# Own terms, queries, relations and lags rearranged in a graph network kernel

## What was changed

The own term of each convolution is made one pass earlier by `RootRows`: that of the first in the sorting pass, scattered with the residual rows in place of the normalised ones; that of the second in the first convolution, stored as a table of its own. The convolutions then only load and add it (`OwnRows`). Relations 0 to 3 are scaled by ScalarE, 4 to 7 are added by VectorE, and GpSimd adds three asides. Queries are no longer stored by the second convolution; the scores pass makes them from loaded rows. In the attention pass the end flag is applied to the sums, `bo` and the residual are added by TensorE in PSUM, and the stages have new orders and lags.

```diff
+class RootRows:
+    def turn(self, pe, at, rows, ready):
+        pe.wait_ge(*ready)
+        if at.has(1):
+            pe.wait_ge(*self.act_t.after(at.back(1), "rows_t"))
+        transpose_rows(pe, self.g, at, self.t_ps, rows).then_inc(*self.pe_t.did("t_ps"))
+    def gelu(self, act, at):
+        act.wait_ge(*self.pe_t.after(at, "t_ps"))
+        if at.has(2):
+            act.wait_ge(*self.pe_r.after(at.back(2), "ps"))
+        act.activation(self.rows_t[at.s][:, 0:at.n, :], self.t_ps[:, 0:at.n, :], ACT.Gelu, bias=self.offset[:, 0:1],
+                       scale=self.gain[:, 0:1]).then_inc(*self.act_t.did("rows_t"))
+    def product(self, pe, at):
+        pe.wait_ge(*self.act_t.after(at, "rows_t"))
+        if at.has(1):
+            pe.wait_ge(*self.act_r.after(at.back(1), "rows"))
+        rows_times(pe, at, self.ps, self.rows_t[at.s], self.weight[:, :], self.bias).then_inc(*self.pe_r.did("ps"))
+    def evacuate(self, act, at, out):
+        act.wait_ge(*self.pe_r.after(at, "ps"))
+        act.copy(out[:, 0:at.n, :], self.ps[:, 0:at.n, :]).then_inc(*self.act_r.did("rows"))
 class Embed:
+    RING = 6
-        out = w.slots("out", [P, B, 1 + 2 * D])
+        outs = [w.sb(f"out{k}", [P, B, 1 + 3 * D]) for k in range(ring)]
...
-                    in_=out[at.s][:, j, 1:1 + 2 * D], in_offset=None).then_inc(*put.did(at))
+                    in_=out(at)[:, j, 1 + D:1 + 3 * D], in_offset=None).then_inc(*put.did(at))
-        self.act = (relu, 1), (scale, 3)
-        self.pool = (root_again, 2), (root, 0), (scatter, 4)
+        self.act = (relu, 1), (scale, 3), (gelu, 4), (own, 5)
+        self.pool = (root_again, 2), (root_first, 0), (scatter, 6)
+        self.pe = (turn, 4), (product, 5)
 # sort_edges, TensorE
-                batches(g.turns, (same, 1), (lookup, 2), (turn, 0))
+                batches(g.turns, (same, 1), (lookup, 2), (turn, 0), *embed.stages(pe, embed.pe))
 class Relations:
-    GROUPS = ((2, 4), (4, 6), (6, 8))
+    ASIDES = 4
+    GROUPS = ((4, 6), (6, 8))
...
     def add_aside(self, pool, at):
-        pool.wait_ge(*self.act_r.after(at, "aside2"))
+        pool.wait_ge(*self.act_r.after(at, "scaled3_2"))
+        pool.tensor_tensor(second, second, first, ALU.add).then_inc(*self.pool_m.did("with1"))
+        pool.wait_ge(*self.pool_m.after(at, "with1"))
+        pool.tensor_tensor(third, third, second, ALU.add).then_inc(*self.pool_m.did("with2"))
+        pool.wait_ge(*self.pool_m.after(at, "with2"))
         pool.wait_ge(*self.dve_m.after(at, f"part{B - 1}_{RELATIONS - 1}"))
-        pool.tensor_tensor(message, message, self.aside[at.s][:, :, :], ALU.add).then_inc(*self.pool_m.did("message"))
+        pool.tensor_tensor(message, message, third, ALU.add).then_inc(*self.pool_m.did("with3"))
 # first_convolution, TensorE and ScalarE
-                    r.scale_product(pe, at, c)
-                    for h in range(len(r.GROUPS)):
+                    for h in range(2):
+                        r.scale_product(pe, at, c, h)
                         r.product(pe, at, c, h)
-                batches(g.turns, (lambda at: r.turn(pe, at), 0), (lambda at: products(at, 0), 1), (turn_own, 1, 1),
-                        (lambda at: products(at, 2), 1), (lambda at: own.product(pe, at), 2, 1), (tails, 4, 1))
+                batches(g.turns, (lambda at: r.turn(pe, at), 0), (lambda at: products(at, 0), 1), (turn_z, 7, 1),
+                        (lambda at: products(at, 2), 1), (lambda at: root.product(pe, at), 8, 1), (tails, 4, 1))
-                        (lambda at: r.scaled(act, at, 0), 1), (lambda at: own.transposed(act, at), 1, 1),
-                        (lambda at: r.scaled(act, at, 2), 1))
+                        (lambda at: r.scaled(act, at, 0), 1), (lambda at: root.gelu(act, at), 7, 1),
+                        (lambda at: r.scaled(act, at, 2), 1), (evacuate, 8, 1))
 # second_convolution, TensorE
-                h0, h1, h2, h3 = [(lambda at, j=j: head(at, j), 8, 1) for j in range(B)]
-                batches(g.turns, (tails, 3, 1), (lambda at: r.turn(pe, at), 0), p00, h0,
-                        (lambda at: own.product(pe, at), 3, 1), p01, h1, (turn_own, 1, 1), p20, h2, p21, h3, (turn_h, 7, 1))
+                batches(g.turns, (tails, 3, 1), (lambda at: r.turn(pe, at), 0), p00, (lambda at: heads(at, 0), 8, 1), p01,
+                        p20, (lambda at: heads(at, 2), 8, 1), p21, (turn_h, 7, 1))
 # edge_scores, TensorE (ScalarE copies h_t and scales the queries out of PSUM)
+                    transpose_rows(pe, g, at, h_ps[at.s % 2], h[at.s]).then_inc(*pe_h.did("h_ps"))
...
+                    rows_times(pe, at, q_ps[at.s % 2], h_t[at.s], weight[:, :], q_bias).then_inc(*pe_q.did("q_ps"))
 # attend, TensorE
+                    bo_added.start(pe, out)
+                    pe.matmul(out, g.ident[:, :], rows, start=False, stop=False, skip_group_check=True)
                     for j in range(at.n):
-                        last = pe.matmul(o_ps[:, j, :], heads_t[at.s][:, j, :], wo_sb[:, :], start=True, stop=True)
+                        last = pe.matmul(o_ps(at)[:, j, :], heads_t[at.s][:, j, :], wo_sb[:, :], start=False, stop=True,
+                                         skip_group_check=True)
-                batches(g.turns, (tails, 0, 1), (times_w2, 5, 1), (turn_heads, 0, 1), (turn_y, 4, 1), (times_wo, 1, 1), (times_w1, 4, 1))
+                batches(g.turns, (times_wo, 5, 1), (turn_y, 7, 1), (times_w1, 7, 1), (tails, 2, 1), (turn_heads, 2, 1),
+                        (times_w2, 7, 1))
 # attend, GpSimd
-                batches(g.turns, (message, 0), (fetch, 0, 1), (with_bo, 1, 1), (lambda at: norm_y.root(pool, at), 4, 1), (with_offset, 6, 1),
-                        (lambda at: norm_z.root(pool, at), 7, 1), (with_gain, 8, 1), (lambda at: norm_x.root(pool, at), 10, 1))
+                batches(g.turns, (lambda at: norm_z.root(pool, at), 9, 1), (message, 0), (with_offset, 6, 1),
+                        (lambda at: norm_y.root(pool, at), 6, 1), (with_gain, 9, 1), (lambda at: norm_x.root(pool, at), 10, 1),
+                        (fetch, 1, 1))
 # attend, ScalarE
-                batches(g.turns, (relu, 10, 1), (scale_z, 7, 1), (scale_y, 4, 1), (copy_heads, 1, 1),
-                        (copy_y, 5, 1), (gelu, 5, 1))
+                batches(g.turns, (relu, 11, 1), (scale_z, 9, 1), (copy_y, 7, 1), (copy_heads, 3, 1), (gelu, 7, 1),
+                        (scale_y, 6, 1))
 # attend, VectorE
-                batches(g.turns, (add_up, 0), (add_tails, 0, 1), (lambda at: norm_x.make_shift(dve, at), 9, 1), (add_h, 2, 1),
-                        (make_x, 8, 1), (lambda at: norm_z.make_shift(dve, at), 6, 1), (stats_y, 2, 1),
-                        (lambda at: norm_y.make_shift(dve, at), 3, 1), (stats_z, 5, 1), (stats_x, 8, 1),
...
+                batches(g.turns, (make_x, 10, 1), (shift_x, 11, 1), (stats_x, 10, 1), (shift_z, 9, 1), (stats_y, 6, 1),
+                        (moments(norm_x), 10, 1), (moments(norm_y), 6, 1), (add_up, 0), (take_ends, 0),
+                        (take_split_ends, 3, 1), (stats_z, 8, 1), (shift_y, 6, 1), (moments(norm_z), 8, 1))
```

More of the change, by code:

```diff
@@ L413, in __init__, with out @@
         self.norms, self.stored, self.put = (first, second), stored, put
+        def out(at):
+            return outs[at.b % ring]
         def load(sp, at):
@@ L436, in add @@
             dve.wait_ge(*first.applied.after(at, "rows"))
-            if at.has(SLOTS):
-                dve.wait_ge(*put.after(at.back(SLOTS)))
-            dve.tensor_tensor(out[at.s][:, :, 1 + D:1 + 2 * D], rows[at.s][:, :, :], h[at.s][:, :, :],
+            if at.has(ring):
+                dve.wait_ge(*put.after(at.back(ring)))
+            dve.tensor_tensor(out(at)[:, :, 1 + 2 * D:1 + 3 * D], rows[at.s][:, :, :], h[at.s][:, :, :],
                               ALU.add).then_inc(*dve_b.did("both"))
@@ L449, in relu, with gelu, own, turn @@
                 act.wait_ge(*dve_b.after(at.back(SLOTS), "both"))
-                act.wait_ge(*second.measured.after(at.back(SLOTS), "stats"))
+                act.wait_ge(*second.taken.after(at.back(SLOTS), "stats"))
             first.apply(act, at, h[at.s], rows[at.s], ACT.Relu)
         def scale(act, at):
[L454 to L461, removed]
+            if at.has(ring):
+                act.wait_ge(*stored.after(at.back(ring)))
+                act.wait_ge(*root.pe_t.after(at.back(ring), "t_ps"))
+            act.copy(out(at)[:, :, 0], place[:, at.columns()]).then_inc(*act_p.did("place"))
+            second.apply(act, at, out(at)[:, :, 1:1 + D], h[at.s], ACT.Identity)
+        def gelu(act, at):
+            root.gelu(act, at)
+        def own(act, at):
+            if at.has(ring):
+                act.wait_ge(*put.after(at.back(ring)))
+            root.evacuate(act, at, out(at)[:, :, 1 + D:1 + 2 * D])
+        def turn(pe, at):
+            root.turn(pe, at, out(at)[:, :, 1:1 + D], second.applied.after(at, "rows"))
+        def product(pe, at):
```

(36 more changed lines are left out.)

465 lines of the change are left out of this document (255 added, 210 removed).

## The computation

```python
# layer 0, twice: relational convolution with 8 relations, own term x @ root + bias
out = gelu(layer_norm(x, ln1_g, ln1_b))
out = rgcn(out, src, dst, edge_attr, W1, root1, b1)   # sum over edges of sum_r edge_attr[e, r] * (x @ W[r])[src]
out = gelu(layer_norm(out, ln2_g, ln2_b))
out = rgcn(out, src, dst, edge_attr, W2, root2, b2)   # rgcn = segment_sum(messages, dst) + x @ root + bias

# layer 1: attention over edges, 8 heads of 16
Q, K, V = x @ Wq + bq, x @ Wk + bk, x @ Wv + bv
attn = sum(Q[dst] * K[src]) * scale + edge_bias[edge_type]
a = softmax of attn over the edges with one dst
out = segment_sum(a * V[src], dst) @ Wo + bo
x = layernorm(x + out, g1, be1)
x = layernorm(x + gelu(x @ W1 + b1) @ W2 + b2, g2, be2)
```

## Baseline

| What | Value |
|---|---|
| median of three runs | 9138.51 us (9131.56 to 9140.18) |
| the profiled execution, its time and its span | 9139.67 us, 9137.9 us |
| granted TensorE clock, mean | 0.834 of full speed |
| scores, 4375 to 4910 us: VectorE, GpSimd busy | 306.3 us, 398.1 us of 535 us |
| own term on TensorE in the second convolution: transposes, product, bias | 60.8, 120.5, 38.1 us |
| own term on TensorE in the first convolution: transposes, product, bias | 60.0, 117.5, 38.9 us |
| bias matmuls of the query, key and value heads | 136.1 us |
| VectorE, adding six relations in the first convolution | 533.9 + 120.9 us |
| ScalarE, scaling relation 0 and relation 1 in the first convolution | 124.2, 124.1 us |

### Its profile

How to read it: one execution, slowest core, us unless ns; L and a number is a source line. 1 busy time by engine, 2 the same in 40 slices (tenths; PEclk the granted TensorE clock), 3 DMA queues, 4 the chain that set the end, 5 groups by cost and what they waited for, 6 DMA issues and landing times. The chain is left out here.

```text
span 9137.9 us, 111803 instructions
## 1 busy us (share of the span) xinstructions
PE 6157.9 (67%) x25210; PEld 3832.4 (42%) x25210; DVE 6659.7 (73%) x24434; ACT 3717.1 (41%) x9243; POOL 5218.1 (57%) x5059
## 2 busy tenths in 40 slices
PE   4455555488887999999000666666999899966400
PEld 1222222377775666665000455453555444434200
DVE  9988888599997777776466777775666699977500
ACT  0133433244443555554221455554555455544300
POOL 0188888455554545542673666665444466657677
PEclk9877777799998999998555777777999999978755
DMA  0133333433332444444563444444666466667533
GB/s 11 33 110 109 111 109 108 72 99 100 99 98 94 163 160 166 166 162 149 175 202 102 129 132 135 134 130 137 193 190 192 153 209 210 209 200 252 194 105 103
DMA packets 1095132, 1280.37 MB, mean 140 GB/s; under 512 B 274430, under 2 KB 690620, under 8 KB 1094348
## 3 DMA queue, kind: packets, MB, share of 16 engines
q1 hardware_dynamic: 965484, 992.88, 33.9%
q0 software_dynamic: 128992, 280.35, 10.5%
HBM read 600.33 MB, written 672.43 MB: 139 GB/s over the span
## 5 line engine op out<-in xcount | busy, mean ns | idle before, releaser
L352 POOL DMA_INDIRECT unit_a_rows<-h,src_of_edge x400 | 388.3, 971 | 467.2 <-DVE unit_a_sums L338 368.1
L1101 DVE SCALAR_TENSOR_TENSOR second_messages<-second_y_ps,record,second_messages 128x128 f32<-128x128 f32 x2000 | 551.2, 343 | 98.5 <-PE second_y_ps L1058 98.4
L850 PE MATMUL sort_at_ps<-sort_free,sort_hi_t 128*128 128x400 f32 x800 | 489.9, 705 | 163.9 <-DVE sort_place L778 163.9
L1058 PE MATMUL second_y_ps<-second_weights,second_rows_t 128*128 128x256 f32 x2400 | 585.1, 381 | 0.0
L1058 PE MATMUL first_y_ps<-first_weights,first_rows_t 128*128 128x256 f32 x2400 | 559.5, 383 | 0.4 <-DVE first_messages L1101 0.4
L1101 DVE SCALAR_TENSOR_TENSOR first_messages<-first_y_ps,record,first_messages 128x128 f32<-128x128 f32 x2000 | 533.9, 342 | 0.6 <-DVE first_messages L1101 0.4
L1058 PEld LDWEIGHTS second_y_ps<-second_weights,second_rows_t 128*128 128x128 f32 x2400 | 450.7, 191 | 77.5
L1058 PEld LDWEIGHTS first_y_ps<-first_weights,first_rows_t 128*128 128x128 f32 x2400 | 448.3, 190 | 79.6 <-DVE first_messages L1101 21.4
L1026 POOL TENSOR_TENSOR second_messages<-second_messages,second_aside 128x512 f32<-128x512 f32 x100 | 153.7, 1537 | 559.8 <-DVE second_messages L1101 559.1
L352 POOL DMA_INDIRECT unit_b_rows<-unit,src_of_edge x400 | 405.3, 1013 | 115.4 <-issue 114.5
L352 POOL DMA_INDIRECT evolved_rows<-scaled,src_of_edge x400 | 398.9, 997 | 122.0 <-issue 113.8
(11 more groups left out here) (506 smaller groups left out, 19620.7 us busy)
## 6 DMA issues: line engine op xcount, KB each, us to landing
x_h<-second_x_h SPq DMA_DIRECT2D x100, 512.0 KB, 4.2
keys_values<-second_qkv SPq DMA_DIRECT2D x100, 512.0 KB, 5.6
sums_wide<-unit_a_sums SPq DMA_DIRECT2D x100, 384.0 KB, 2.4
z_by_node<-sort_out SPq DMA_DIRECT2D x100, 258.0 KB, 3.8
sort_rows<-in_x SPq DMA_DIRECT2D x100, 256.0 KB, 3.0
first_own<-embedded SPq DMA_DIRECT2D x100, 256.0 KB, 3.7
sums_a<-first_sums SPq DMA_DIRECT2D x100, 256.0 KB
z<-first_out SPq DMA_DIRECT2D x100, 256.0 KB, 2.5
```

The lines of the kernel that those rows point to most:

```text
L352: pool.indirect_dma_start(out=slots[at.s][:, j, 0:width], out_offset=None, in_=table[:, :], in_offset=bass.IndirectOffsetOnAxis(ap=numbers ...
L850: pe.matmul(at_ps[j % 2][:, :], hi_t[at.s][:, j, :], free[j % 2][:, :], start=True, stop=False)
L1058: last = pe.matmul(self.y_ps[h][:, k, :, :], self.rows_t[at.s][:, c + k, :], self.weights[:, a:b, :], start=True, stop=True, skip_group_ch ...
L1101: dve.scalar_tensor_tensor(message, self.y_ps[h][:, k, rel - a, :], at.field(self.g, j, rel), so_far, ALU.mult, ALU.add).then_inc(*self.dv ...
```

## Expected

Bounds were taken per pass: TensorE in the second convolution, VectorE in the first, no engine in attention, gathers in the scores. Terms -310 - 50 - 170 + 30 + 10 sum to -490, or 8,650 us, range 8,470 to 8,820.

## Measured

New time over old: 0.9572, so faster.

The median fell from 9138.86 us (four runs, 9131.56 to 9140.18) to 8745.08 us (four runs, 8742.54 to 8750.64): a ratio of 0.9572 with a 95% interval of [0.9555, 0.9588], 394 us less. The forecast was 490 us less.

A forecast was written before the change was run, and what follows sets the result against it.

The forecast's parts named there:

- forecast to lose 310 us: Second convolution: TensorE-bound, it loses its own term and the heads' query third; GpSimd then ends last, at 1,220 us.
- forecast at -170: Attention: bound by no engine; the bias add leaves GpSimd and the lags open the ring of in-order engines, to 1,040 us.
- forecast 50: First convolution: VectorE-bound, it loses a third of 655 us with two relations fewer; pass at 1,075 us, minus 50.
- two more adds of 1.3 to 1.5 us per batch, make about 1,090: Second convolution: GpSimd, 711 us busy and 115 of issue, reaches about 1,090 us with these adds and ends last.
- 130 of start and drain: Second convolution: start and drain, taken on top of GpSimd's about 1,090 us, bring the pass to 1,220 us.
- 405 us off 1447: Second convolution: TensorE loses own term, query third and some 60 us of bias matmuls, about 405 us; 1040 stay.
- three engines near one limit: First convolution: TensorE at 956 us, GpSimd at 993 and ScalarE at some 835 give a pass of 1,075 us.
- some 200 us more: Attention: TensorE gains about 200 us of work as the bias add leaves GpSimd.
- forecast at +30: Sort: TensorE's 2.2 us and ScalarE's 1.3 us more per batch are about swallowed by TensorE's 3.3 us idle on pairs.
- The feared case: Sort: all 3.5 us per batch show, plus 350; with attention and second convolution worse, about 9,390 us; slower given 0.05.
- +6.7 for +10: Scores: they stay bound by their gathers, plus 10 us for the tail query.

## Review

### Why the forecast had the direction, and missed the second convolution

**The main cause of the gain: TensorE was relieved where it was the limit, and attention's lags were opened.** The second convolution was forecast to lose 310 us because TensorE, 1447 of 1530 us busy, loses the own term and the queries. That mechanism was right: with these moved and the relations split as before, the pass took 1252.6 us instead of 1551.5, 299 less. In attention, forecast at -170 and measured at -162, the new orders and lags make 121 us, as a run with the old ones showed. The first convolution adds 57 (forecast 50). The whole kernel went from 9139 to 8745 us.

**The step that failed: the two further adds on GpSimd in the second convolution.** The forecast priced them as time of GpSimd alone: "two more adds of 1.3 to 1.5 us per batch, make about 1,090", which then ends last, and 130 of start and drain. The price on GpSimd was right: 974 us busy and 113.5 of issue are 1,088. But GpSimd did not end last: it waited 194 us for tiles from ScalarE. What the forecast left out is that operations of VectorE stand still while such an add runs. The pass took 1358 us where 1,220 was forecast. Without the two adds, which leaves two relations out of the sum, it took 1236. With fills of nearly their length in their place, which only write, it took 1270. VectorE's busy time follows: 1042 us with the adds, 921 without, 949 with the fills. Of the 121 us between, the largest part is one operation on 128x4 elements, the variance of the norm: 88 us for 17, as the third add, now behind two others, is running when it starts. The residual add (the old rows added to the result) took 105 us for 68, the adding of the own term 152 for 115.

| second convolution, against the kernel without the two adds | VectorE busy | pass |
|---|---|---|
| whole change | +121.0 us | +122.1 us |
| fills in place of the adds | +28.2 us | +33.9 us |
| whole change, adds one batch later | +96.2 us | +121.9 us |

The fills show that what the adds do to VectorE, rather than GpSimd's occupancy, makes most of the cost. That the standstill passes into the time one to one is not shown: it fits the first two rows, with the adds a batch later 26 us of the pass lie beyond it, and with VectorE's shift moved ahead of its relations VectorE was busy for 10 us less than after the change while the pass took 75 more. The fills are 0.2 us shorter than the adds, so they put back 189 of 254 us of GpSimd's time; what the last 65 would cost wasn't measured.

The trace before held a warning. The same add of 128x512 took 1.27 us in the first convolution and, in steady state, 1.57 in the second, where it began 0.23 us into VectorE's residual add. The forecast took the longer figure for GpSimd's own price; it was a standstill, and with three adds per batch VectorE was the second to start in some 84 of 100 batches. The Trainium skill, "SBUF — State Buffer", section "Who interferes with whom", states that a VectorE instruction with two inputs in SBUF contends with a GpSimd instruction that reads SBUF and not with one that only writes it. The trace agrees: the residual add, which reads two tiles, takes 0.68 us beside fills and 1.14 beside an add, while the relation adds, which read one of their tensors from PSUM, took 339 ns with three adds per batch and 343 with one. The same section has it that a VectorE operation in a two-port mode and one of GpSimd exclude each other: whichever issues first gets the shared ports for its whole length, and the other waits fully. No row shows the mode of VectorE's variance operation, which reads one tile, but the trace shows such a wait: it took 0.17 us without the adds and 1.03 beside one, and ended 0.02 to 0.03 us behind whatever it ran into, an add or a fill. The other waits were nearly as full. The residual add, 0.68 us alone, ended 0.55 us behind the add that it ran into, and GpSimd's second add, 1.27 us alone, 1.12 us behind the residual add: each of the three had only some 0.13 to 0.15 us of its length done ahead of the other's end.

**What TensorE lost was over-counted.** The forecast took 405 us off 1447 by the busy times of single lines; measured, TensorE fell by 305, to 1142. The lines that went were priced well: own term, query third and its bias had 219, 144 and 57 us before. But lines overlap each other on this engine: the seven largest groups after sum to 1302 us for 1142 of union. And the relation products, 3200 before and after, sum to 861 us for 792. Some of that may be waiting that shows as matmul time: the unscaled ones took 394 ns each after and 381 without the two adds, where TensorE was busy for 1101 us. It did not decide the sum, since no engine is the limit there.

**The first convolution came out near its forecast, with GpSimd and TensorE close to its length.** The forecast had three engines near one limit. GpSimd was sized at 993 us and came to 883 busy and 112 of issue, 995 of 1066; TensorE was sized at 956 and came to 961; ScalarE was sized at 835 and came to 792, so it was not one of them. With fills for two of the adds GpSimd had 42 us less, VectorE as much as before, and the pass took 49 us less, which fits GpSimd as its limit. With the old split alone the pass took 66 us more, so its whole gain is the split's. The same split costs 106 in the second convolution. Both halves together lose 40 us: the change with the old split takes 8705 us, less than the 8745 of the whole. Two differences stand on record. In the first, VectorE was the limit (1068 of 1125 us) and had a third of its relations to lose, in the second it wasn't. And in the first the three adds do not lengthen VectorE's work (843 us with three, 878 with one), in the second they do (1042 and 921).

**Attention's figure had no sum behind it.** That 170 came so close to 162 is in part luck. The forecast gave TensorE some 200 us more there. Its new matmuls, bias and residual, did take 39 and 127 us, but its busy time fell from 787 to 735: the granted clock rose from 0.73 to 0.90 of full speed, and the two largest products went from 418 to 296 and from 392 to 282 ns each. VectorE, called far from full at 857 us, ended at 977 of 1091. Between the run with the old lags and the whole change it gained 127 us with the same instructions, and its variance operation, 138 ns with the old lags and 817 with the new, ended within 0.03 us of a GpSimd add in 77 of 101 cases. What this costs the pass was not tested.

**The sort was forecast at +30 and took +3.** The own term of the first convolution was to be swallowed by TensorE's wait on the pairs, 3.3 us per batch, and was: TensorE's busy time rose by 114 us and ScalarE's by 128, while the wait fell from 334 to 100 us. TensorE had been priced at 2.2 us more per batch; the own term's lines did take 235 us, but the matmuls beside them got shorter, with the clock granted at 0.85 for 0.76. The feared case, in which all of that shows, did not come. The scores (+6.7 for +10) and a cost that the sum had left out (+9.3 ahead of the sort, where VectorE prepares a bias) are small. All terms together: 117 missing in the second convolution, 8 in attention, 9 ahead of the sort, less 7, 27, 3 and 4 gained elsewhere, are the 93 us by which the profiled execution missed the sum. That it missed by no more is in part luck: 134 us of misses were offset by 41 that other passes gained beyond their figures.

### What to carry to other kernels

When work is offered to GpSimd, price it twice: as its own time, and as time in which operations of VectorE stand still, those that read two tiles and also a small one that reads one; 254 us of adds lengthened the second convolution by 122 us here. Moving such adds in time need not help: one batch later they freed one operation of VectorE and hit another. And one split of the work need not suit two passes of the same shape: judge it in each by which engine is the limit there, here 66 us gained in one and 106 lost in the other.

### What the hardware showed that was not expected

- An operation on VectorE of 128x4 elements that reads one tile, 170 ns by itself, took 1030 ns when it began 0.26 us into a GpSimd add of 128x512; the GpSimd add itself takes 1.59 us for 1.27 when it starts while VectorE's residual add runs.
- Two GpSimd fills of 128x1152, 1.06 us each, ran beside VectorE's residual add, which took its 0.68 us as without them. The small operation of one tile was held by such a fill: in the ten batches where they met it ended 0.03 us behind the fill, after up to 1.7 us.
- TensorE's mean granted clock was higher in the passes that became better filled: 0.73 of full speed in attention before, 0.85 with the new operations and old lags, 0.90 with the new lags; in the sort 0.76 to 0.85, where the lookup's matmul went from 705 to 627 ns. The wait of TensorE on ScalarE's normalised rows in attention fell over the last of these steps from 281 to 145 us.
